# One-hot matrices of the edge stages: four tiles in one comparison instead of one each

**Profiler page.** The page is one execution under the profiler, slowest core; times in us unless marked ns, Lnnn a source line. Parts: engine busy times, 40 slices in busy tenths (PEclk is TensorE's granted clock), DMA queues, the critical chain, the costliest instruction groups (busy, mean ns, idle before and its releaser), DMA issues. The chain is left out here.

```text
span 4115.3 us, 94944 instructions
## 1 busy us (share of the span) xinstructions
PE 3256.6 (79%) x23054; PEld 2433.2 (59%) x23055; DVE 2715.2 (66%) x8345; ACT 2314.1 (56%) x8773; POOL 2167.2 (53%) x2273
## 2 busy tenths in 40 slices
PE   2549999999999777299953348899899998864998
PEld 2336666666666566299952226666566666543898
DVE  3247777777788777444423338888788888786677
ACT  1236666566667422144421238888888888632576
POOL 1067777667777135533336457777777777222000
PEclk9769987779899855599986669999999999855999
DMA  3355554444454333222224445555555555122122
GB/s 80 84 131 132 131 129 124 118 121 122 127 131 126 103 121 101 73 76 78 79 86 131 132 128 142 139 135 133 135 135 130 138 137 130 50 99 97 54 68 65
DMA packets 549848, 458.08 MB, mean 111 GB/s; under 512 B 329225, under 2 KB 473499, under 8 KB 549521
## 3 DMA queue, kind: packets, MB, share of 16 engines
q0 software_dynamic: 105536, 249.16, 22.4%
q1 hardware_dynamic: 443985, 205.98, 19.2%
HBM read 378.39 MB, written 76.21 MB: 110 GB/s over the span
## 5 line engine op out<-in xcount | busy, mean ns | idle before, releaser
L877 DVE TENSOR_TENSOR acc<-acc,ps 128x384 f32 x1664 | 903.5, 543 | 172.6 <-PE ps L902 121.3
L600 POOL DMA_INDIRECT e1g<-rows,e1idx x832 | 833.9, 1002 | 290.8 <-issue 245.7
L889 ACT ACTIVATE e1msg<-e1g,e1wt 128x32 f32<-128x32 f32 x4160 | 907.4, 306 | 131.4 <-PE ps L902 111.6
L600 POOL DMA_INDIRECT e0g<-rows,e0idx x832 | 809.4, 973 | 291.1 <-issue 246.9
L889 ACT ACTIVATE e0msg<-e0g,e0wd 128x64 f32<-128x64 f32 x2704 | 690.3, 334 | 159.3 <-PE ps L902 145.3
L901 PE MATMUL ps<-e0onehot,e0msg 128*128 128x128 f32 x3328 | 662.6, 328 | 56.1 <-DVE e0onehot L848 46.3
L901 PE MATMUL ps<-e1onehot,e1msg 128*128 128x128 f32 x3328 | 612.4, 309 | 97.8 <-DVE e1msg L851 75.0
L901 PEld LDWEIGHTS ps<-e0onehot,e0msg 128*128 128x128 f32 x3328 | 494.2, 213 | 175.2 <-issue 114.9
L901 PEld LDWEIGHTS ps<-e1onehot,e1msg 128*128 128x128 f32 x3328 | 466.0, 202 | 216.0 <-DVE e1msg L851 87.8
L902 PE MATMUL ps<-e0onehot,e0wt 128*4 128x128 f32 x1664 | 349.0, 295 | 0.0
L902 PE MATMUL ps<-e1onehot,e1wt 128*8 128x128 f32 x1664 | 339.4, 287 | 0.0
(11 more groups left out here) (347 smaller groups left out, 5219.4 us busy)
## 6 DMA issues: line engine op xcount, KB each, us to landing
e0relrow<-rel_rows SPq DMA_DIRECT2D x52, 512.0 KB
e1relrow<-rel_rows SPq DMA_DIRECT2D x52, 512.0 KB
ex_xs<-xs SPq DMA_DIRECT2D x56, 256.0 KB
ys<-ex_out SPq DMA_DIRECT2D x56, 256.0 KB
e0g<-rows,e0idx POOLq DMA_INDIRECT x832
e0edw<-edst SPq DMA_DIRECT2D x832, 3.0 KB
e1g<-rows,e1idx POOLq DMA_INDIRECT x832
e1edw<-edst SPq DMA_DIRECT2D x832, 6.0 KB
```

What stands on the lines that cost most here:

```text
L600: nc.gpsimd.indirect_dma_start(g[:, u, j, :], None, k.rows, bass.IndirectOffsetOnAxis(ap=idx[:, u, j:j + 1].bitcast(U32), axis=0),).then_i ...
L877: nc.vector.tensor_tensor(window, window, aggr[j % NSLOT], ALU.add).then_inc(S("added"), 1)
L889: last = nc.scalar.activation(msg[:, j % NSLOT, h * DH:(h + 1) * DH], g[:, u, j, h * DH:(h + 1) * DH], ACT.Copy, scale=weight(u, j)[:, h, :])
```

**Old kernel.**

| What | Value |
|---|---|
| Time, median of 3 | 4094.03 us |
| Profiled execution, span | 4115.3 us |
| PE busy | 3256.6 us (79%) |
| DVE busy | 2715.2 us (66%) |
| ACT busy | 2314.1 us (56%) |
| L848, one-hots of the first edge stage | 832 of mean 313 ns |
| L848, one-hots of the second | 832 of mean 298 ns |
| Next tile's start on PE after a tile's, timeline near 3009 us | 0.97 us |
| The same, timeline near 903 us | 1.67 us |
| L877, additions to `acc`, both stages | 1664 of mean 543 ns |

**Computes.**

```python
e = e_src[src] + e_dst[dst]
e = jnp.where(e >= 0, e, NEG_SLOPE * e)
emax = jax.ops.segment_max(e, dst, num_segments=n)
ex = jnp.exp(e - emax[dst])
denom = jax.ops.segment_sum(ex, dst, num_segments=n)
a = ex / denom[dst] * dist
m = ft[src] * a
out = jax.ops.segment_sum(m, dst, num_segments=n)
```

**Modification.** The one-hot ring has eight places in place of four. At each fourth tile one `tensor_tensor` compares two broadcast operands and fills four places; the comparison before was a `tensor_scalar` for each tile. The semaphore `onehot` counts groups of four, and the wait on `summed` that stood ahead of each one-hot stands ahead of VectorE's messages too.

```diff
+HOT = 4
+HOTS = 2 * HOT
...
-        onehot = k.sb(t + "onehot", [P, NSLOT, P])
+        onehot = k.sb(t + "onehot", [P, HOTS, P])
...
             def onehot_of(dve, c, u, j):
+
                 dve.wait_ge(S("summed"), c * CH + (j + 1))
-                nc.vector.tensor_scalar(onehot[:, j % NSLOT, :], k.iota_b[:, :], relc[:, u, j:j + 1], None, ALU.is_equal).then_inc(S("onehot"), 1)
+                each = k.iota_b[:, :].rearrange("p (z n) -> p z n", z=1).to_broadcast([P, HOT, P])
+                mine = relc[:, u, j:j + HOT].rearrange("p (j z) -> p j z", z=1).to_broadcast([P, HOT, P])
+                nc.vector.tensor_tensor(onehot[:, j % HOTS:j % HOTS + HOT, :], each, mine, ALU.is_equal).then_inc(S("onehot"), 1)
...
-                onehot_of(dve, c, u, j)
+                if j % HOT == 0:
+                    onehot_of(dve, c, u, j)
                 if j in BY_DVE:
+                    dve.wait_ge(S("summed"), c * CH + (j + 1))
...
-                pe.wait_ge(S("onehot"), n)
+                pe.wait_ge(S("onehot"), c * (CH // HOT) + (j // HOT + 1))
...
-                    nc.tensor.matmul(aggr[q][:, s, :], msg[:, q, s * P:(s + 1) * P], onehot[:, q, :], start=True, stop=True)
-                nc.tensor.matmul(aggr[q][0:H, KD, :], hj(wt[:, u, :])[:, :, j], onehot[:, q, :], start=True, stop=True).then_inc(S("summed"), 1)
+                    nc.tensor.matmul(aggr[q][:, s, :], msg[:, q, s * P:(s + 1) * P], onehot[:, j % HOTS, :], start=True, stop=True)
+                nc.tensor.matmul(aggr[q][0:H, KD, :], hj(wt[:, u, :])[:, :, j], onehot[:, j % HOTS, :], start=True, stop=True).then_inc(S("summed"), 1)
```

**After the run.** Run time went up by 0.88%.

The kernel takes 4130.10 us (median of 4, 4124.24 to 4132.25) against 4096.78 us (median of 4): a ratio of 1.0088, 95% interval 1.0059 to 1.0117. It is slower by 33 us by the medians and 36 us by the ratio (24 to 48 us), and the predicted 4028 us and its range are missed.

The account below looks back on a forecast made before the run. The prediction took TensorE, with VectorE at about its pace, as the bound at 2.4 GHz. Gains of 22 and 11 us from fewer one-hots and 33 us at the chunk's start sum to 66 us: 4028 us, range 3965 to 4095 us.

Parts of the forecast that it names:

- What bounds the stages: Both edge stages: at 2.4 GHz TensorE's tiles take about 1.0 us, and VectorE about keeps that pace.
- The removal of three of four one-hots: Both edge stages: VectorE saves 87 us over 104 chunks; counted as time, 22 us in the second, 11 in the first.
- The wait at the chunk's start in the first stage: TensorE waits 49 us there for a one-hot; making tile 3's before VectorE's pause gains two thirds, 33 us.
- The way to a slower kernel that was named: Wide operation holds VectorE 0.39 us longer, delaying messages and score steps: 162 us against 87 saved, 4169 us; chance 0.09.

**Why the prediction was wrong.**

**What bounds the stages.** The prediction took TensorE and VectorE as the bound where the TensorE clock is at 2.4 GHz, because VectorE's work for a tile takes about the 1.0 us of TensorE's. This is the step that failed. What bounds them is GpSimd, which fetches the rows. Its 16 gathers of a chunk take 0.95 us each with 0.3 us between, and with the copy of the indices a chunk takes 20.9 us at the least and 21.8 us in the median; in the second edge stage it runs them back to back from 2395.4 to 3530.9 us, with practically no wait for the other engines. Chunks that VectorE and TensorE do in 20.2 us (19.1 us in the first stage) only bring them sooner to the point where they wait for rows. GpSimd looked idle for a quarter of the time (298.3 of 400 us busy in a window of the second stage, and hundreds of us of idle "issue"); this idle time is the 0.3 us between two gathers, which stood there in every kernel tried. In the first stage the bound is shared: in the profiled execution of before GpSimd waited 28.5 us for places.

**The main cause of the 36 us.** The four-wide comparison reads two tensors in SBUF for 0.67 us, and of the gathers of GpSimd that began early in one (0.165 us or more before its end), 137 of 165 ended only about 0.83 us after its end, 0.33 us late on average, and 26 more with the message behind it. The gathers of both stages went from 1643.3 to 1696.8 us (+53.5), and the second stage, from first to last gather, from 1135.5 to 1168.5 us with gathers 32.3 us longer. With one of the two inputs put into PSUM, and the instruction, width, place and ring left as they are, 1 of 143 was held, the gathers took 1634.6 us, and the kernel took 4066.5 us, 0.38% less than the kernel before where the four-wide one took 0.88% more.

**The removal of three of four one-hots: 87 us of VectorE's time.** Right as a size: VectorE is busy 85.7 us less, and the wide operation's distance to the next start is 0.60 us, as where one starts at 2920.02 us and VectorE's next operation at 2920.62 us. Wrong was to count 33 us of it as time (22 us in the second stage and 11 us in the first). From last addition to last addition, a chunk that finds its rows ready, at the full granted clock, takes 19.12 us before and 19.13 us after in the first stage, 20.19 and 20.13 us in the second, so that even there the pace gained 3 us at most over a stage. Without the hold on the gathers, with one input in PSUM, the whole change is worth 0.38% (0.19% to 0.57%), 16 us, and the gathers of that kernel were 8.7 us shorter than before. Where the rest of these 16 us comes from stays open. The other way round, with one-hots one by one that read their row in PSUM, which cost VectorE 79.7 us more but held 1 gather of 220, the kernel gained 0.21%. And with two tiles in one comparison a ready chunk took 0.25 us less, and the time stayed where it was (0.00%).

**The wait at the chunk's start in the first stage: 33 us.** The prediction held that TensorE waits there for tile 3's one-hot, and that making it before VectorE's pause would give the wait back. This step failed, too. Tile 3's one-hot was there early, and TensorE did tile 3 sooner, but then it waited for tile 4's. In one chunk before, TensorE began tile 4 at 420.81 us, 2.37 us after the rescaling of `acc` at 418.44; in one after, at 424.61 us, 2.47 us after the rescaling at 422.14. Over the 52 chunks of the stage the medians are 2.40 and 2.47 us. The one-hots of tiles 4 to 7 come after two additions and take 0.67 us where one took 0.28:

```profile
422.14 0.16 DVE L880 TENSOR_TENSOR acc<-acc,ps 128x3 f32 x1 [1.39 <-issue]
...
423.80 0.67 DVE L853 TENSOR_TENSOR e0onehot<-iota_b,e0relc 128x512 f32<-128x512 bf16 x1
...
424.61 0.71 PE L908 MATMUL ps<-e0onehot,e0msg 128*128 128x128 f32 x4 [0.68 <-DVE e0onehot L853]
```

The lead of one tile was spent within one tile, and TensorE's wait for one-hots in 800 us rose from 34.2 to 46.1 us.

**The way to a slower kernel that was named.** It had the wide operation delay VectorE's messages and score steps behind it, for 4169 us. With four `tensor_scalar` at the same place, which hold VectorE longer, the kernel took 4097.6 us, 0.28% above the kernel before. So that way exists at most at about 11 us; the delay that counted was on another engine, which no part of the prediction had.

**What to carry to other kernels.**

Find the engine that never waits for the others, even when its busy share is low: add the fixed gap between its instructions to their length, and ask whether the sum times their number is the length of the stage. When a VectorE operation is made longer or given a second input in SBUF, look at what GpSimd does in the same stretch, indirect DMAs included, and price each start that falls into the operation. A constant operand that lies in PSUM can take the conflict away. It is free in a wide operation (679 ns either way), and costs VectorE time in short ones (298 to 340 ns), which paid here all the same, by 9 us, as the gathers came out 10.8 us shorter.

**What the runs showed of the hardware.**

- A gather (an indirect DMA issued on GpSimd, 128 rows) takes 0.95 us; one that is held by a VectorE operation ends about 0.83 us after that operation's end, or after the next one's if that follows without a gap and holds as well. A `tensor_tensor` of 512 columns with two SBUF tensors held 137 of the 165 gathers that began early in it (1.47 and 1.59 us long), the messages with two SBUF tensors 62 of 67; with one input in PSUM the same `tensor_tensor` held 1 of 143 (0.96 us), and the additions, which have one input in PSUM, 0 of 452. That two SBUF inputs are what matters agrees with the page "SBUF — State Buffer" of the Trainium skill, section "SBUF: two separate sides".
- A `tensor_scalar` with its one tensor and its output in SBUF holds gathers too: of 2048 columns in bf16, 60 of 67; of 128 columns from bf16 to f32, 38 of 140, while 76 of these took their usual time; with its tensor in PSUM as f32, 1 of 220. I had expected that only two tensors do this. A `tensor_tensor` of 128 columns held 124 of 175.
- The loss does not go with the columns. Gathers held until the one-hot's end lost, over both stages, 11.2 us with 1664 `tensor_tensor` of 0.28 us, 22.6 us with 832 of 0.41 us and 45.3 us with 416 of 0.68 us, and in the last case 17.5 us more by the message behind it.
- A fill of 0.64 us on GpSimd between the copy of the indices and the first gather added only about 0.13 us: it ran in 0.82 us that passed there anyway.
